# Six steps of layer 3's own work moved beside the first pairs of its top-k search, norm gains and shifts folded into weights and biases, and a new weaving table

**Profile.** How to read it: one execution, slowest core, us unless ns; L and a number is a source line. 1 busy time by engine, 2 the same in 40 slices (tenths; PEclk the granted TensorE clock), 3 DMA queues, 4 the chain that set the end, 5 groups by cost and what they waited for, 6 DMA issues and landing times. The chain is left out here.

```text
span 5291.6 us, 58321 instructions
## 1 busy us (share of the span) xinstructions
PE 4047.1 (76%) x16660; PEld 1871.0 (35%) x16660; DVE 3994.3 (75%) x7871; ACT 2963.8 (56%) x5740; POOL 2507.6 (47%) x2324
## 2 busy tenths in 40 slices
PE   5776878868877788877888687886887778877676
PEld 1332244423443234422444234442344323443233
DVE  3325688967889678885888778886778867888698
ACT  3443566645666456655566566664566645666443
POOL 1214255544556355562554535544455534556365
PEclk8876898868988788878888699876888777887555
DMA  1000000000000000000000000000000000000000
GB/s 80 1 24 2 2 1 25 1 3 3 1 25 1 3 3 1 25 0 3 3 1 25 3 2 1 25 1 3 3 1 25 1 3 3 1 25 1 2 1 3
DMA packets 7995, 44.07 MB, mean 8 GB/s; under 512 B 848, under 2 KB 848, under 8 KB 7248
## 3 DMA queue, kind: packets, MB, share of 16 engines
q1 hardware_dynamic: 7632, 39.89, 2.0%
HBM read 37.52 MB, written 2.36 MB: 8 GB/s over the span
## 5 line engine op out<-in xcount | busy, mean ns | idle before, releaser
L2032 DVE MAX8 m<-top 128x8 f32<-128x512 f32 x2048 | 1288.4, 678 | 0.2
L2094 POOL TENSOR_SCALAR top<-top,m 128x512 f32<-128x512 f32 x512 | 810.0, 1582 | 965.8 <-DVE m L2032 837.6
L2036 DVE MATCH_REPLACE8 top<-m,top 128x512 f32<-128x512 f32 x1536 | 1026.0, 675 | 0.3
L289 PE MATMUL bank<-arena,consts 128*128 128x512 f32 (+1 forms) x912 | 621.3, 773 | 82.7 <-POOL arena L1644 37.0
L2100 POOL TENSOR_TENSOR top<-top 128x512 f32<-128x512 f32 x512 | 651.4, 1272 | 15.0
L289 PE MATMUL bank<-arena,weights 128*128 128x512 f32 (+8 forms) x976 | 552.2, 686 | 58.3 <-DVE arena L1224 29.5
L1901 PE MATMUL bank<-consts,top 128*128 128x128 f32 x2048 | 401.0, 329 | 208.7 <-POOL top L2100 154.7
L289 PE MATMUL bank<-arena 128*64 128x128 f32 (+3 forms) x3200 | 479.5, 377 | 41.4 <-ACT arena L1085 41.0
L1980 ACT ACTIVATE top<-bank 128x512 f32<-128x512 f32 x512 | 305.3, 596 | 295.2 <-PE bank L1901 294.9
L1901 PEld LDWEIGHTS bank<-consts,top 128*128 128x128 f32 x2048 | 290.7, 169 | 478.0 <-POOL top L2100 314.9
L289 PE MATMUL bank<-top,vt 128*9 128x128 f32 x4096 | 340.8, 321 | 135.8 <-ACT top L1980 135.8
(11 more groups left out here) (293 smaller groups left out, 6468.1 us busy)
## 6 DMA issues: line engine op xcount, KB each, us to landing
arena<-experts_dram SPq DMA_DIRECT2D x32, 768.0 KB, 6.8
weights<-weights_dram SPq DMA_DIRECT2D x1, 6982.0 KB, 19.2
hold<-x_dram SPq DMA_DIRECT2D x9, 256.0 KB, 2.7
out_dram<-x_out SPq DMA_DIRECT2D x9, 256.0 KB, 3.2
consts<-consts_dram SPq DMA_DIRECT2D x1, 1759.5 KB, 23.6
rot<-consts_dram SPq DMA_DIRECT2D x1, 1024.0 KB, 25.6
```

The lines of the kernel that those rows point to most:

```text
L289: return nc.tensor.matmul(o, lhsT, rhs, start=start, stop=stop)
L2032: nc.vector.max(m8[:, slot(p, e), k], src).then_inc(SB["top"], 1)
L2036: nc.vector.match_replace(wk_[e], m8[:, slot(p, e), k], sc[slot(p, e)] if k == 0 else wk_[e], -3e38).then_inc(SB["rest"], 1)
L2094: nc.gpsimd.tensor_scalar(pp[e], sc[slot(p, e)], m8[:, slot(p, e), TOPK // 8, 0:1], None, ALU.is_ge).then_inc(SB["kept"], 1)
```

**Timings so far.**

- median of 3 runs: 5306.54 us (5289.95 to 5325.58)
- profiled execution, its own time: 5293.35 us
- its span: 5291.6 us, 58321 instructions
- TensorE matmul busy: 4047.1 us (76%)
- VectorE busy: 3994.3 us (75%)
- ScalarE busy: 2963.8 us (56%)
- GpSimd busy: 2507.6 us (47%)
- granted TensorE clock, mean: 0.801
- MAX8 and MATCH_REPLACE8: 1288.4 us and 1026.0 us of VectorE
- first pass ends, last pass begins: about 527 us, about 4928 us

**Computes.**

```python
    # layer 0: the linear attention's output norm, ahead of the gate and Wout
    (x - mu) * rsqrt(var + EPS) * ln_g + ln_b
    ...
    # layer 1, branch s: time mixing, two layers
        normed = _layer_norm(x, ln_w, ln_b)
        k = jnp.einsum('btd,ed->bte', normed, Wk)
        v = jnp.einsum('btd,ed->bte', normed, Wv)
        r = jax.nn.sigmoid(jnp.einsum('btd,ed->bte', normed, Wr))
        kv = k * v
        state = DECAY * state + (1.0 - DECAY) * kv_t
        y = r * state @ Wo
        return x + y
    ...
    # layer 1, branch g: the feed-forward of each of two layers
        h = (h - mu) / jnp.sqrt(var + 1e-05) * lg + lb
        h = h @ w1 + b1
        a, g = jnp.split(h, 2, axis=-1)
        h = a * jax.nn.gelu(g, approximate=False)
        x = x + h @ w2 + b2
    ...
    # layer 3, branch s: sparse attention plus linear attention
        q = _layernorm(q, q_gamma, q_beta)
        k = _layernorm(k, k_gamma, k_beta)
        scores = jnp.einsum('bhnd,bhmd->bhnm', q, k) / jnp.sqrt(jnp.float32(D))
        aw = jax.nn.softmax(scores, axis=-1)
        topk = max(1, int(N * TOPK_RATIO))        # 25 of 512
        kth = jax.lax.top_k(aw, topk)[0][..., -1:]
        mask = (aw >= kth).astype(aw.dtype)
        aws = aw * mask
        aws = aws / (aws.sum(-1, keepdims=True) + 1e-08)
        o_s = jnp.einsum('bhnm,bhmd->bhnd', aws, v)
        qf = jax.nn.softmax(q, axis=-1)
        kf = jax.nn.softmax(k, axis=-1)
        kv = jnp.einsum('bhnd,bhne->bhde', kf, v)
        z = jnp.einsum('bhnd,bhd->bhn', qf, kf.sum(axis=2))
        o_l = jnp.einsum('bhnd,bhde->bhne', qf, kv) / (z[..., None] + 1e-06)
        o = (a * o_s + (1.0 - a) * o_l)
        return o @ Wproj.T + bproj
    # layer 3, branch g: a coupling net of 18 dependent steps (3 small layers,
    # then 3 cycles of 4 small layers and a twist)
```

**Modification.** The last six of layer 3's own eleven steps (the softmax over the eight channels of a head, the linear attention and its scaling) no longer run ahead of the search but beside its first two pairs; with them 13 steps of the coupling net run there in place of 7. The tiles of layer 3 get other places in `top` to allow it. In the three norms with gain and shift, the shift is gone from VectorE's path: in layer 1 gains are multiplied into Wk, Wv, Wr and w1 in the setup, and shifts become biases, made by small matmuls in the setup; in layer 0 gain and gate are applied ahead of the wait for the root, and the shift enters by a GpSimd operation and a second matmul that accumulates into the output product. The table SEARCH is another.

```diff
@@ -217,8 +217,8 @@
         return self.sem[name], self.base[name] + count
 
 
-SEARCH = ("0000100201010030021112113101013222312310616122002111002021101011112002002502113221005112311121015201"
-          "0101302020401110411016002325101031121000317241204340612534014140310010200000100100001010000000001456")
+SEARCH = ("0100001101010110313101111102014430103203524241042002012030121030211001100413012310002320321101061200"
+          "220121311002010212002301312110003202130051261242502400224210344000001010011020010010002011202010035d")
...
@@ -339,6 +340,14 @@
                     for n, (name, part) in enumerate((name, part) for name in ("gamma", "beta") for part in range(2)):
                         r = nc.tensor.transpose(A[0][:, 128 * n:128 * n + 128], W(f"l3_{name}", lo=128 * part, n=128), C("ident"))
                     r.then_inc(S["by_channel"], 1)
+                    for i in range(DEPTH):
+                        for n, name in enumerate(("Wk", "Wv", "Wr")):
+                            mm(A[1][:, DEPTH * n + i:DEPTH * n + i + 1], W(f"l1_{name}{i}"), W(f"l1_ln_b{i}"))
+                        for n, (o, w) in enumerate(HCH):
+                            at = 8 + 6 * i + 2 * n
+                            mm(A[1][0:w, at:at + 1], W(f"l1_w1_{i}", lo=o, n=w), W(f"l1_lb{i}"))
+                            r = mm(A[1][0:w, at + 1:at + 2], W(f"l1_w1_{i}", lo=HID + o, n=w), W(f"l1_lb{i}"))
+                    r.then_inc(S["shifts"], 1)
 
                 @block.scalar
...
@@ -374,6 +383,16 @@
                     v.wait_ge(*S("head_mean", 1))
                     for n, w3 in enumerate(heads):
                         tt(w3, w3, head_sum[:, n, :, None].to_broadcast([128, 2 * H3, D3]), ALU.subtract)
+                    v.wait_ge(*S("shifts", 1))
+                    for n, share in enumerate((0.5 * (1.0 - 0.95), 1.0, 0.5)):
+                        ts(mix_bias[:, n], A[1][:, DEPTH * n:DEPTH * n + DEPTH], share, None, ALU.mult)
+                    for i in range(DEPTH):
+                        for n, (o, w) in enumerate(HCH):
+                            for part, name in enumerate(("b1a", "b1g")):
+                                at, b = 8 + 6 * i + 2 * n + part, W(f"l1_{name}{n}_{i}")
+                                tt(b, b, A[1][0:w, at:at + 1], ALU.add)
+                        for name, gain in (("Wk", "ln_w"), ("Wv", "ln_w"), ("Wr", "ln_w"), ("w1_", "lg")):
+                            ts(W(f"l1_{name}{i}"), W(f"l1_{name}{i}"), W(f"l1_{gain}{i}"), None, ALU.mult)
                     v.wait_ge(*S("by_channel", 1))
                     nc.vector.tensor_copy(by_channel[:], A[0][:, 0:512:128]).then_inc(S["by_channel_sb"], 1)
...
@@ -417,17 +436,13 @@
             def dve(self, v):
                 S, n = self.S, self.n
                 yield "hop"
+                if self.gain is not None:
+                    v.wait_ge(*S(n + "_sq", 1))
+                    stt(self.dst, self.xc, self.gain, self.scale, ALU.mult, ALU.mult).then_inc(S[n + "_g"], 1)
+                    v.wait_ge(*S(n + "_g", 1))
                 yield "hop"
                 v.wait_ge(*S(n + "_rs", 1))
-                if self.gain is None:
-                    tt(self.dst, self.xc, self.rs, ALU.mult).then_inc(S[n], 1)
-                else:
-                    stt(self.dst, self.xc, self.gain, self.rs, ALU.mult, ALU.mult).then_inc(S[n + "_g"], 1)
-                    v.wait_ge(*S(n + "_g", 1))
-                    if self.scale is None:
-                        ts(self.dst, self.dst, self.shift, None, ALU.add).then_inc(S[n], 1)
-                    else:
-                        stt(self.dst, self.dst, self.shift, self.scale, ALU.add, ALU.mult).then_inc(S[n], 1)
+                tt(self.dst, self.xc if self.gain is None else self.dst, self.rs, ALU.mult).then_inc(S[n], 1)
                 yield "hop"
 
         def idle(kinds):
...
@@ -742,8 +758,10 @@
                 yield "l0"
             yield "hop"
             yield from L.norm.pe(pe)
+            pe.wait_ge(*S("shifted", 1))
+            mm(A[2], W("l0_Wout"), L.sgb, True, False)
             pe.wait_ge(*S("on", 1))
-            mm(A[2], W("l0_Wout"), L.og).then_inc(S["s"], 1)
+            mm(A[2], W("l0_Wout"), L.og, False, True).then_inc(S["s"], 1)
             yield "hop"
             yield "hop"
 
@@ -812,6 +830,8 @@
             S, L = S0, Layer0
             yield from idle("hop hop hop hop hop hop hop hop")
             cp = L.cp.pool(g)
+            g.wait_ge(*S("op_sg", 1))
+            nc.gpsimd.tensor_scalar(L.sgb, sg, W("l0_ln_b"), None, ALU.mult).then_inc(S["shifted"], 1)
             yield "hop"
             for n in range(18):
                 i = n // 2
...
@@ -1025,11 +1045,11 @@
                 act(L.rs, L.rs, ACT.Exp, scale=-0.5).then_inc(S["mix_rs"], 1)
                 yield
                 a.wait_ge(*S("k", i + 1))
-                act(L.k_sb, A[3], ACT.Copy, scale=0.5 * (1.0 - 0.95)).then_inc(S["k_sb"], 1)
+                act(L.k_sb, A[3], ACT.Identity, scale=0.5 * (1.0 - 0.95), bias=mix_bias[:, 0, i:i + 1]).then_inc(S["k_sb"], 1)
                 yield
                 table(TANH, GELU, SILU)
                 a.wait_ge(*S("r", i + 1))
-                act(L.sr, A[3], ACT.Tanh, scale=0.5).then_inc(S["sr"], 1)
+                act(L.sr, A[3], ACT.Tanh, scale=0.5, bias=mix_bias[:, 2, i:i + 1]).then_inc(S["sr"], 1)
                 yield
 
             def query_root(i):
@@ -1155,13 +1175,11 @@
                 src = L.hin[i]
                 yield
                 v.wait_ge(*S("mix_rs", i + 1))
-                stt(L.nrm, A[2], W(f"l1_ln_w{i}"), L.rs, ALU.mult, ALU.mult).then_inc(S["mix_g"], 1)
-                v.wait_ge(*S("mix_g", i + 1))
-                ts(L.nrm, L.nrm, W(f"l1_ln_b{i}"), None, ALU.add).then_inc(S["mix"], 1)
+                tt(L.nrm, A[2], L.rs, ALU.mult).then_inc(S["mix"], 1)
                 yield
                 v.wait_ge(*S("k_sb", i + 1))
                 v.wait_ge(*S("v", i + 1))
-                tt(A[2], A[2], L.k_sb, ALU.mult).then_inc(S["kv"], 1)
+                stt(A[2], A[2], mix_bias[:, 1, i:i + 1], L.k_sb, ALU.add, ALU.mult).then_inc(S["kv"], 1)
                 v.wait_ge(*S("kv", i + 1))
                 nc.vector.tensor_tensor_scan(L.state, C("decay").to_broadcast([128, T]), A[2], 0.0, ALU.mult,
                                              ALU.add).then_inc(S["state"], 1)
...
@@ -1662,14 +1680,14 @@
         class Layer3:
 
             def __init__(L):
-                L.carve = Carve(0, 14 * T, top)
-                L.sq, L.rs, L.spare = (L.carve() for _ in range(3))
-                L.qk, L.qk2 = (L.carve(2 * T).rearrange("p (a q c) -> p a q c", a=2, q=NT) for _ in range(2))
-                L.cp = Coupling(S3, "L3", 1, xn_b[:], P, [th_b[:], og_t, og, og_t, og, og_t], small[:])
-                L.mu, L.var, L.mx = (L.carve(NT * 2 * H3) for _ in range(3))
+                L.sq, L.rs = sc[0:2]
+                L.qk, L.qk2 = (top[:, T * o:T * o + 2 * T].rearrange("p (a q c) -> p a q c", a=2, q=NT) for o in (6, 10))
+                L.cp = Coupling(S3, "L3", 1, xn_b[:], P, [th_b[:], og_t, og, og_t, og, og_t], small)
+                L.mx, L.qft = ex[0][:, 0:NT * 2 * H3], pp[1]
+                L.carve = Carve(8 * T, 9 * T, top)
+                L.kvm = L.carve(H3 * 9).rearrange("p (h d) -> p h d", d=9)
+                L.mu, L.var = (L.carve(NT * 2 * H3) for _ in range(2))
                 L.zi = L.carve(NT * H3).rearrange("p (q h) -> p q h", q=NT)
-                L.qft = L.spare
-                L.kvm = L.sq[:, 0:H3 * 9].rearrange("p (h d) -> p h d", d=9)
                 L.lx = Norm(S3, "xn", x[:], [], xn_b[:], L.sq, L.rs, banks=X)
 
         Layer3 = Layer3()
...
@@ -1678,15 +1696,18 @@
         SC = D3 ** -0.5
         GH = NT * H3
         PARTS = [(n, part, slice(GH * part, GH * part + GH)) for n, part in enumerate((1, 0))]
-        BEFORE = 11
-
-        def beside(steps, cp, last=None):
+        OWN, BEFORE = 11, 5
+
+        def beside(steps, mine, cp, last=None):
 
             left = 18 - BEFORE
+            at = [*range(0, 8, 2), *range(7, 3 + left)]
             for n, _ in enumerate(steps):
-                if n % 2 == 0 and n // 2 < left:
+                if n in at:
+                    if n in at[:OWN - BEFORE]:
+                        next(mine)
                     next(cp)
-                if last and n == 2 * left:
+                if last and n == at[-1] + 1:
                     last()
                 yield
 
...
@@ -1720,14 +1741,14 @@
                 for q in range(NT):
                     r = mm(F[2][:, 0:H3 * 9], L.qk2[:, 1, q], vt[:, q].rearrange("p h d -> p (h d)"), q == 0, q == NT - 1)
                 r.then_inc(S["kv"], 1)
-                pe.wait_ge(*S("mask", 4))
+                pe.wait_ge(*SB("sc", 3))
                 for q in range(NT):
                     r = nc.tensor.transpose(F[0][:, 128 * q:128 * q + 128], L.qk2[:, 0, q], C("ident"))
                 r.then_inc(S["qf_turn"], 1)
```

(45 more changed lines are left out.)

**Estimate beforehand.** The prediction took the chain of waits in program order, neither VectorE nor TensorE throughout, as the bound. Last pass -9, folding -24, setup +6 and loop -42 gave -69 us, from 5306 to 5237 us, range 5170 to 5300.

**Outcome.** Run time went down by 1.6%.

The changed kernel takes 5223.53 us (median of 4 runs, 5213.18 to 5229.97) where the kernel before took 5304.94 us beside it; the ratio is 0.984, 95% interval 0.9808 to 0.9872. The profiled execution has a span of 5219.2 us. The head of the changed kernel's page, then the busy time by stretch of the third loop pass and of two parts of it that lie as far into the pass as those of the earlier trace rows. The long stretch of the earlier trace rows is as long as a pass but not one: it begins 13.4 us into the pass that runs from 1771.6 to 2399.2 us. Its sums serve all the same.

What follows compares the result with a forecast made beforehand.

Steps and rivals of the forecast that it cites:

- 24 us for the folding: Norms: folded shifts remove 4.4 us of VectorE per item, 35 us for eight; two thirds, 24 us, taken as won.
- larger setup: Setup before the passes: costs about 6 us more, estimated from operations of 0.2 to 0.8 us each.
- 42 us for filling the slack at the front of each loop pass: Loop passes: earlier search and new table put one to two pairs into the front; 6 us a pass, 42 in all.
- forecast 51 for loop and last pass together: Seven loop passes, 42 us from filling the front, and last pass, 9 us from the earlier search start.
- 9 us for the last pass: Last pass: search starts about 20 us earlier; moved VectorE work of about 8 us and waits come back; 9 us won.
- The strongest way to the other side: Loop: late steps among searches and layer 0 hold engines; 8 us a pass lost, near 5335 us; over 1% slower 0.10.
- forecast sum of -69 us: Whole kernel: last pass -9, folding -24, setup +6, loop -42; from 5306 to 5237 us.

**Why the time came out as forecast though its terms did not.**

**The main cause.** The folding of the norms gives by itself as much as the whole change. (In layer 1 gains and shifts went into weights and biases; in layer 0 the gain is applied ahead of the wait, and the shift goes by GpSimd and a second matmul.) With this alone, the search, layer 3 and weaving table untouched, the kernel ran at 0.9835 of the time of before (interval 0.9785 to 0.9885); the whole change ran at 0.984 (0.9808 to 0.9872). The gains of the parts do not add: moved steps and new table together, without the folding, gave 0.9917, about 44 us, and beside the folding nothing measurable. Put the other way round, the folding added last is worth about 41 us (0.9917 to 0.984).

**The forecast took 24 us for the folding, less 6 for a larger setup; by itself it was worth about 87 us net (5291 x 0.0165).** This is the term that was mis-sized. The direct part was about right: VectorE is busy 494.6 us of a loop pass on average in place of 498.7, and layer 1 of the first item, which runs with no search beside it, took 239.3 us in place of 243.1 to 246.3 in three kernels that do not fold. The setup was about right, too: layer 0 of the first item ended at 119.6 us in place of 112.7, 6.9 us later. What the forecast lacked is that with folding alone the average loop pass got shorter by 18 us (610.7 in place of 628.9 us, in the traced execution, which was 26 us faster than the median of its kernel), and not by 4. TensorE was busy 467 to 479 us of a pass where it had been busy 482 to 501 us, for two matmuls more, and its granted clock was 0.85 to 0.87 in place of 0.81 to 0.84. Of the 18 us, layer 0 has 2.9, layer 1 9.4 and layer 2 5.9. Nothing was removed from layer 2. One pass of each kernel from the start of layer 2 to the end of the pass: before, with folding alone, and with moved steps and new table but no folding:

```profile
3437.60:3655.20 217.60, 163.98 (x566) 71.35 (x562) 183.09 (x319) 120.29 (x197) 121.04 (x97) 0.72 0.01 2
3371.80:3581.40 209.60, 152.68 (x566) 66.63 (x560) 182.72 (x319) 120.52 (x197) 121.02 (x98) 0.77 0.01 2
3434.90:3643.40 208.50, 146.40 (x567) 65.06 (x561) 182.03 (x319) 117.77 (x195) 120.75 (x98) 0.81 0.01 2
```

The columns after the length are the busy times of TensorE's matmuls and weight loads, VectorE, ScalarE and GpSimd, then the granted clock. VectorE has the same 319 instructions and 183 us of work in each, and TensorE needs less time for as many matmuls. The averages over seven passes are 215.9, 210.0 and 208.4 us. So part of the gain is no removed work at all, and either part of the change brings it; that is one reason why the gains do not add. The price of a removed operation was read from that operation's row, while a loop pass also depends on the clock at which TensorE, busy over three quarters of it, is run.

The Trainium skill, "TensorE: Matmul & The Clock Gate", section "What's actually happening", says that the throttled clock is the default and that activity releases it. By that rule the same instruction stream may run at either of the two levels, 1.2 and 2.4 GHz, and a wait taken out may give back more than itself. The traces agree as far as this: two passes of the kernel before with the same instructions had layer 0 in 105.6 us at a granted clock of 0.92, and in 116.4 us at 0.82.

```profile
3034.50:3140.10 105.60, 84.76 (x200) 29.55 (x200) 63.18 (x111) 67.00 (x103) 24.36 (x23) 0.92 0.00 1
4293.60:4410.00 116.40, 95.20 (x200) 33.57 (x200) 63.56 (x111) 67.01 (x103) 24.37 (x23) 0.82 0.00 1
```

What is shown is that less work in the chain, a higher clock and an average pass 18 us shorter come together. That the length of the pass decides the clock is made unlikely: with 4.3 us of idling put at the head of each item's pass, passes grew by 3.0 us on average and kept a clock of 0.85 to 0.87. That the last norms before layer 2 give most of the gain is made unlikely, too: folding the feed-forward norms alone gave 0.996 (0.9925 to 0.9995), 0.4% and at most 0.75% of the time of before, where all folding gave 1.65%. Which waits in the time mixing or in layer 0 do the rest, and how much of it is caused by the clock rather than only seen with it, stays open.

**The forecast took 42 us for filling the slack at the front of each loop pass; this step failed.** The slack was filled: VectorE was busy 76.8 us of layer 0 in place of 63.2. But layer 0 took 120.3 us, 119.6 on average over the seven passes, in place of 105.6 to 116.4, on average 111.5.

```profile
3003.40:3123.70 120.30, 97.46 (x230) 36.14 (x230) 76.80 (x138) 72.78 (x112) 33.20 (x31) 0.83 0.00 1
```

VectorE idles over a third of that stretch, and still layer 0 became 8 us longer on average when 13.6 us of VectorE work, 30 matmuls and some operations of ScalarE and GpSimd were added. A likely reading, which no run isolates, is that the idle time lay inside chains from TensorE to ScalarE to VectorE and back, and that an operation of the search put into such a chain delays the next link. The kernel with moved steps and new table but without the folding shows the exchange by itself: layer 0 took 118.5 us in place of 111.5, layer 1 295.9 in place of 301.5. Together that is 414.4 us in place of 413.0, so filling the front won nothing. That kernel's passes were 6 us shorter all the same, all of it in layer 2 (208.4 in place of 215.9 us), which begins with as many MAX8 still to do as before, 82. So its 44 us are near the forecast 51 for loop and last pass together, but they do not come from the forecast mechanism, and beside the folding they vanish.

**The forecast took 9 us for the last pass; that pass took 365.8 us in place of 362.8.** This failed as well. The first MAX8 did begin 30.4 us into the pass in place of 49.9. But the third pair could not begin before the coupling net's last product: those products lie in VectorE's order among the first two pairs, and the net's 18 dependent steps, now woven with MAX8, score copies and table loads, took until 75.4 us in place of 67.3. VectorE waited 11.44 us for the last of them, and the third pair began at 76.0 us in place of 73.0, the 3 us by which the pass grew. The start of the search was no bound; the coupling net was. How much of the 3 us the moved steps cost is not settled: without the folding, with moved steps and new table, the last pass took 363.5 us, and a kernel with the folding and the new table but the old layer 3 had one of 366.5 us, though the same instructions took 362.8 us with the old table.

**The strongest way to the other side** was that moved steps crowd the front, for 8 us lost a pass. It comes about if the weaving table is left as it was: the changed kernel with the old table took 5370.58 us, ratio 1.0163, with passes of 634 to 639 us, layer 0 swollen to 126 to 130 us, and the search done about 36 us before layer 2 was. The new table is what prevents that; alone on the old kernel it gave 0.9979 (0.9954 to 1.0004), which cannot be told from nothing.

So the forecast sum of -69 us and the measured -81 us agree by luck: the folding by itself gave some 69 us more than was put down, and the loop term and the last pass, 51 us together, gave nothing beside it. The forecast's time was right; its split was not.

**What to carry to other kernels.**

When a change has several parts, run each alone and the rest without it before trusting the sum: here one part gave by itself what the whole gave, and the others gave half of it alone and nothing beside it. Idle time of an engine in a stretch of short dependent steps need not be room for other work: 13.6 us put into it here made the stretch 8 us longer. Look at several passes of a loop one by one, with the granted clock of each, and stage by stage, those included that the edit did not touch: where the same instructions take 618 and 638 us, an operation removed can be worth more than its own row, and a difference of one pass proves little.

**What the runs showed of the hardware that was not expected.**

Passes of one loop with identical instructions differ by 20 us of 620 within one execution, in step with the granted clock of TensorE (0.81 to 0.84), while the other engines' busy times agree to 1 us. A stage that an edit leaves alone can change with it: layer 2 went from 215.9 to 210.0 us on average when norms of layers 0 and 1 were folded, its first 40 us from a clock of 0.59 to 0.79 to one of 0.91. The spread differs from kernel to kernel: the feed-forward folding alone ran from 5192.68 to 5259.65 us in eight runs and up to 5282.79 us in all ten, the new table alone from 5266.37 to 5279.06 us in ten. And 36 setup matmuls of one column each took 7.12 us together, about 0.2 us each.
